# Graph attention over 8192 x 8192: pair sums of the weights, exponents dealt anew between the engines, and one exponent ahead of each maximum pass

**Profile.** The page is one execution under the profiler, slowest core; times in us unless marked ns, Lnnn a source line. Parts: engine busy times, 40 slices in busy tenths (PEclk is TensorE's granted clock), DMA queues, the critical chain, the costliest instruction groups (busy, mean ns, idle before and its releaser), DMA issues.

```text
span 1313.0 us, 21845 instructions
## 1 busy us (share of the span) xinstructions
PE 1118.7 (85%) x8864; PEld 458.6 (35%) x8864; DVE 1195.1 (91%) x1167; ACT 1081.3 (82%) x1099; POOL 227.7 (17%) x184
## 2 busy tenths in 40 slices
PE   2516777999899997999899998999889998999996
PEld 1502222333333332433334333433333333443332
DVE  6899999999899998999899998999899997888664
ACT  5868888898888988898888998898888997776664
POOL 0001111112021212112021212112021211113021
PEclk9858998999999999999999999999999999999998
DMA  9598786777567674666567675667566673330000
GB/s 256 225 353 307 291 301 230 252 248 246 192 232 250 228 270 166 251 233 248 209 228 249 230 265 183 242 244 250 196 238 243 228 269 129 129 129 17 1 13 4
DMA packets 55028, 278.24 MB, mean 212 GB/s; under 512 B 21136, under 2 KB 21136, under 8 KB 22160
## 3 DMA queue, kind: packets, MB, share of 16 engines
q1 hardware_dynamic: 53616, 272.66, 58.8%
q0 software_dynamic: 1312, 4.20, 1.1%
HBM read 274.74 MB, written 2.10 MB: 211 GB/s over the span
## 4 chain that ended last, share of the span: by engine, by line
PE 35%; DVE 33%; issue 16%; ACT 14%; DMA 1%; DVEq 0%; POOL 0%; SPq 0%; ACTq 0%; POOLq 0%
DVE dump L659 18%; PE acc L865 16%; DVE weights L703 13%; PE masked_ps L846 9%; PE dens L882 8%; ACT weights L458 4%; ACT weights L454 4%; ACT codes L444 2%; ACT shifts L498 1%; PE aux L900 1%; PE aux L813 1%; ACT u_rows L480 1%; ACT codes L412 1%; ACT masked_ps L467 1%; DMA adj_buf<-in_adj 1%
## 5 line engine op out<-in xcount | busy, mean ns | idle before, releaser
L458 ACT ACTIVATE weights<-weights,s_cols 128x1024 f32<-128x1024 f32 (+1 forms) x512 | 533.8, 1053 | 159.9 <-DVE weights L703 152.1
L703 DVE SCALAR_TENSOR_TENSOR weights<-u_rows,v_cols,masked_ps 128x1024 f32<-128x1024 f32 (+1 forms) x512 | 575.5, 1159 | 78.3 <-PE masked_ps L846 69.7
L659 DVE CUSTOM_DVE_ANT_0 dump<-s_rows,codes 128x2048 uint8<-128x2048 bf16 x256 | 599.4, 2341 | 7.2 <-ACT codes L444 5.0
L865 PE MATMUL acc<-weights,ent 128*64 128x512 f32 x2048 | 513.9, 618 | 42.5 <-ACT weights L458 28.5
L444 ACT ACTIVATE codes<-adj_buf 128x2048 fp8e4<-128x2048 int32 x196 | 371.1, 1896 | 9.6 <-DMA adj_buf<-in_adj 9.5
L846 PE MATMUL masked_ps<-shifts,codes 128*128 128x128 bf16 x4096 | 292.9, 222 | 86.5 <-ACT masked_ps L467 35.3
L846 PEld LDWEIGHTS masked_ps<-shifts,codes 128*128 128x128 fp8e4 x4096 | 235.7, 99 | 353.0 <-DVE weights L703 170.2
L882 PE MATMUL dens<-weights,ones 128*32 128x512 f32 x2048 | 273.6, 606 | 0.0
L320 POOL TENSOR_SCALAR codes<-adj_buf 128x2048 uint8<-128x2048 int32 x60 | 125.4, 2090 | 517.4 <-DVE chunk_max L659 490.7
L865 PEld LDWEIGHTS acc<-weights,ent 128*64 128x64 f32 x2048 | 123.8, 138 | 228.8 <-issue 148.6
L882 PEld LDWEIGHTS dens<-weights,ones 128*32 128x32 f32 x2048 | 40.3, 108 | 176.0 <-issue 171.1
(11 more groups left out here) (102 smaller groups left out, 297.2 us busy)
## 6 DMA issues: line engine op xcount, KB each, us to landing
adj_buf<-in_adj SPq DMA_DIRECT2D x256, 1024.0 KB, 4.8
ent<-in_L_gnn_entity_embs SPq DMA_DIRECT2D x4, 512.0 KB, 6.9
codes<-in_x SPq DMA_DIRECT2D x4, 512.0 KB, 9.5
x_tile<-in_x POOLq DMA_DIRECT2D x7, 256.0 KB, 6.3
out<-h_tile POOLq DMA_DIRECT2D x7, 256.0 KB, 4.8
x_tile<-in_x POOLq DMA_DIRECT2D x2, 128.0 KB, 4.9
out<-h_tile POOLq DMA_DIRECT2D x2, 128.0 KB, 2.8
a_sb<-in_L_gnn_a SPq DMA_DIRECT2D x2, 0.2 KB, 2.3
```

Of the source, the lines that this page charges most:

```text
L458: nc.scalar.activation(weights[:, n, cols], weights[:, n, cols], ACT.Exp, bias=s2_cols[:, j:j + 1]).then_inc(weights_ready, 1)
L659: dve.tensor_tensor_reduce(out=dump[:, :], in0=s2_rows[:, c * CH:(c + 1) * CH], in1=codes[:, code_slot(g, c), k, :].bitcast(U8), scale=1.0 ...
L703: dve.scalar_tensor_tensor(out=weights[:, n, cols], in0=u_rows[:, g % 2, 0:w], scalar=v_cols[:, j:j + 1], in1=mask_slot(s), op0=ALU.max, o ...
L865: pe.matmul(acc[odd * F:(odd + 1) * F, w], ent[:, j + odd, 0:F], weights[:, n, cols.start + w.start:cols.start + w.stop], start=(j == 0), ...
```

**Starting point.**

- time, median of 3 runs: 1316.88 us (1313.61 to 1317.82)
- profiled execution: its own time, its span: 1314.74 us, 1313.0 us
- busy: TensorE, VectorE, ScalarE, GpSimd: 1118.7, 1195.1, 1081.3, 227.7 us
- share of the chain that ended last: TensorE, VectorE, issue, ScalarE: 35%, 33%, 16%, 14%
- exponents of VectorE (L703): count, busy, idle just before: 512, 575.5 us, 78.3 us
- maximum passes (L659): count, busy, mean; read-out, mean: 256, 599.4 us, 2341 ns; 81 ns
- exponential of ScalarE (L458) of 128 x 1024, mean from 1090 to 1200 us: 1149 ns
- adjacency chunks: count, size, issue to landing: 256, 1024 KB, 4.8 us

**Reference program.**

```python
h = jnp.maximum(_layernorm(x, axis=-1), 0.0)          # x: 8192 x 64, f32
Wh = h @ W                                            # W: 64 x 64
We = entity_embs @ W                                  # entity_embs: 8192 x 64
scores = (Wh @ a1)[:, None] + (We @ a2)[None, :]      # 8192 x 8192
e = jnp.where(scores > 0, scores, 0.2 * scores)
e = jnp.where(adj > 0, e, -9e15)                      # adj: 8192 x 8192, int32
attention = jax.nn.softmax(e, axis=1)
return x + jax.nn.elu(attention @ entity_embs + h)
```

**Change tried.** Nine of the 64 steps of a middle group, in place of eight, have their exponent made by ScalarE, and 15 of the first group in place of 16. GpSimd makes no codes of the last group, and the tile of a group whose codes it makes is another one. For the last two groups GpSimd adds the weights of two steps (`add_pair`), and TensorE sums these pair sums over 4 or 8 steps at once for the denominators (`sum_pairs`) in place of each step's weights. At a group's end ScalarE copies the feature sums ahead of the first weights of the next group, and the denominators after the second, each with a wait of its own; the diagonals of the shifts are made one chunk later in the middle groups. In each chunk with two steps VectorE does the first step ahead of the maximum pass and the second behind it; before, both came behind.

```diff
--- before.py
+++ after.py
@@ -39,7 +39,7 @@
     UNIT = 2.0 ** -9
     SPREAD = 0.25
 
-    ON_ACT = {8: tuple(range(5, 64, 8)), 4: tuple(range(3, 64, 4))}
+    ON_ACT = {8: tuple(range(5, 54, 6)), 4: tuple(range(5, 64, 4))}
     PARTS = 4
     JP, TP = NJ // PARTS, NT // PARTS
 
...
@@ -186,11 +187,37 @@
         def half_tiles(g, h):
             return range(h * FT, min((h + 1) * FT, SIZES[g]))
 
+        def code_slot(g, c):
+            return (NC * g + c) % RING
+
         def weight_slot(s):
 
             g = s // NJ
             h = s // NW % 2 if HALVES[g] == 1 else 0
             return s % NW, slice(h * BANK, h * BANK + width(g))
+
+        def pooled(g):
+
+            return g >= NG - 2
+
+        def pair_count(s):
+
+            return (s - NJ * (NG - 2)) // 2 + 1
+
+        def pair_sum(s):
+
+            n = pair_count(s) - 1
+            if HALVES[s // NJ] == 2:
+                slot, tile, tiles = code_slot(NG - 1, n // 2 % 2), FT + 2 * (n % 2), 2
+            else:
+                slot, tile, tiles = code_slot(NG - 1, n // 4 % 2), FT + n % 4, 1
+            return codes[:, slot, tile:tile + tiles, :].bitcast(F32).rearrange("p a b -> p (a b)")
+
+        PAIR_STEPS = [4, 8]
+
+        def dens_by(g):
+
+            return sum(NJ // n for n in PAIR_STEPS[:g + 3 - NG])
 
         summed_by, last_user = [], []
         count, users = 0, {}
...
@@ -201,7 +228,7 @@
             last_user.append(max([users[b] for b in spots if b in users], default=None))
             for b in spots:
                 users[b] = s
-            per = 2 if halves == 2 else 4
+            per = 2 if halves == 2 or pooled(s // NJ) else 4
             if s % per == 0:
                 count += 1
             summed_by.append(count)
...
@@ -242,7 +269,7 @@
                 users[b] = s
 
         def on_pool(q):
-            return chunks[q][0] > 0 and chunks[q][2] % 4 == 3
+            return 0 < chunks[q][0] < NG - 1 and chunks[q][2] % 4 == 1
 
         pool_chunks = [q for q in range(NQ) if on_pool(q)]
         act_chunks = [q for q in range(NQ) if not on_pool(q)]
...
@@ -317,8 +341,25 @@
                     pool.wait_ge(masked, JC * (old + 1))
                 else:
                     pool.wait_ge(ln_step, 5)
+                if q == first_chunk[g] + 1:
+                    pool.wait_ge(row_step, ROW_STEPS * g)
                 pool.tensor_scalar(codes[:, code_slot(g, c), k, :].bitcast(U8), adj_buf[:, q % NA, :], 1.0, 0.0,
                                    ALU.min, ALU.max).then_inc(pool_coded, 1)
+
+            def add_pair(s):
+
+                g = s // NJ
+                pool.wait_ge(weights_ready, dve_count[s + 1])
+                n = pair_count(s) - 1
+                if g == NG - 2 and n < 4:
+                    pool.wait_ge(masked, NJ * g)
+                elif g == NG - 2:
+                    pool.wait_ge(dens_summed, (n - 4) // 2 + 1)
+                else:
+                    pool.wait_ge(dens_summed, dens_by(NG - 2) - 1 + (n - NJ // 2) // 4)
+                (n0, cols0), (n1, cols1) = weight_slot(s - 1), weight_slot(s)
+                pool.tensor_tensor(pair_sum(s), weights[:, n0, cols0], weights[:, n1, cols1],
+                                   ALU.add).then_inc(paired, 1)
 
             def load_rows(g):
                 rows = slice(first_tile[g] * P, first_tile[g + 1] * P)
...
@@ -382,21 +423,26 @@
 
 
             PLACES = {4: 0, 8: 1, 12: 2, 16: 3, 20: 4, 28: 5, 36: 6, 40: 7, 44: 8, 48: 9, 52: 10}
+
+            def beside(s):
+                g, j = s // NJ, s % NJ
+                if pooled(g) and s % 2 == 1:
+                    add_pair(s)
+                if g > 0 and j in PLACES:
+                    finish(g - 1, PLACES[j])
+                    if PLACES[j] == 10:
+                        load_rows(g)
+
             for q in range(first_chunk[1], NQ):
                 pool.wait_ge(maxed, q - 1)
                 if on_pool(q):
                     make_code(q)
                 for s in range(steps_by(q - 1), steps_by(q)):
-                    g, j = s // NJ, s % NJ
                     if s == 0:
                         load_rows(0)
-                    if g > 0 and j in PLACES:
-                        finish(g - 1, PLACES[j])
-                        if PLACES[j] == 10:
-                            load_rows(g)
-            for part in range(11):
-                finish(NG - 2, part)
-            load_rows(NG - 1)
+                    beside(s)
+            for s in range(steps_by(NQ - 1), NS):
+                beside(s)
             for part in range(11):
                 finish(NG - 1, part)
             pool.wait_ge(stored, 16 * NG)
...
@@ -475,10 +521,14 @@
 
             def copy_sums(g):
                 act.wait_ge(summed, summed_by[NJ * (g + 1) - 1])
+                nc.scalar.activation(u_rows[:, g % 2, 0:width(g)], acc[:, 0:width(g)],
+                                     ACT.Copy).then_inc(sums_copied, 1)
+
+            def copy_dens(g):
+                if pooled(g):
+                    act.wait_ge(dens_summed, dens_by(g))
                 if g > 0:
                     act.wait_ge(sums_turned, 2 * g)
-                nc.scalar.activation(u_rows[:, g % 2, 0:width(g)], acc[:, 0:width(g)],
-                                     ACT.Copy).then_inc(sums_copied, 1)
                 nc.scalar.activation(densT[:, :], dens[:, :], ACT.Copy).then_inc(sums_copied, 1)
 
             def make_exp(g):
...
@@ -499,10 +549,14 @@
                                                 scale=row_shift[:, k:k + 1])
                 last.then_inc(shifts_ready, 1)
 
+            def sooner(s):
+                if s >= NJ and s % NJ == 0:
+                    copy_sums(s // NJ - 1)
+
             def later(s):
                 g, j = s // NJ, s % NJ
                 if g > 0 and j == 1:
-                    copy_sums(g - 1)
+                    copy_dens(g - 1)
                 if g > 0 and j == 31:
                     make_exp(g - 1)
                 if g + 1 < NG and j in (41, 45) and (j - 41) // 4 < HALVES[g + 1]:
...
@@ -539,12 +594,17 @@
                     if on_act(s + 3) and not swapped(s + 3):
                         make_relu(s + 3)
                     later(s)
-                if q + 1 in first_chunk:
+
+                if q + 1 in first_chunk and chunks[q][0] in (0, NG - 2, NG - 1):
                     make_diagonals(chunks[q][0])
+                if q in first_chunk[2:NG - 1]:
+                    make_diagonals(chunks[q][0] - 1)
             for s in range(steps_by(NQ - 1), NS):
+                sooner(s)
                 make_weights(s)
                 later(s)
             copy_sums(NG - 1)
+            copy_dens(NG - 1)
             make_exp(NG - 1)
 
         @block.vector
...
@@ -700,6 +760,8 @@
                 n, cols = weight_slot(s)
                 if last_user[s] is not None:
                     dve.wait_ge(summed, summed_by[last_user[s]])
+                    if pooled(last_user[s] // NJ):
+                        dve.wait_ge(paired, pair_count(last_user[s]))
                 dve.scalar_tensor_tensor(out=weights[:, n, cols], in0=u_rows[:, g % 2, 0:w],
                                          scalar=v_cols[:, j:j + 1], in1=mask_slot(s),
                                          op0=ALU.max, op1=ALU.add).then_inc(exponent_ready, 1)
...
@@ -733,7 +795,17 @@
                 if g >= 0 and j == 19:
                     divide(g)
 
+            def make_step(s):
+                if not on_act(s):
+                    make_exponent(s)
+                later(s)
+
             for q in range(NQ):
+
+                steps = range(steps_by(q - 1), steps_by(q))
+                ahead = 1 if len(steps) == 2 and q not in first_chunk else 0
+                for s in steps[:ahead]:
+                    make_step(s)
                 take_max(q)
                 if q < PARTS:
                     centre(q)
...
@@ -748,14 +820,10 @@
                     make_consts()
                 if q + 1 in first_chunk:
                     make_shifts(chunks[q][0])
-                for s in range(steps_by(q - 1), steps_by(q)):
-                    if not on_act(s):
-                        make_exponent(s)
-                    later(s)
+                for s in steps[ahead:]:
+                    make_step(s)
             for s in range(steps_by(NQ - 1), NS):
-                if not on_act(s):
-                    make_exponent(s)
-                later(s)
+                make_step(s)
             take_dens(NG - 1)
             divide(NG - 1)
 
...
@@ -857,14 +925,30 @@
                 if s == 0:
                     pe.wait_ge(s1_step, 4)
                 if j == 0 and g > 0:
-                    pe.wait_ge(sums_copied, 2 * g)
+                    pe.wait_ge(sums_copied, 2 * g - 1)
                 for h in range(halves):
                     w = half(g, h)
                     for odd in range(2):
                         n, cols = weight_slot(s + odd)
```

(40 more changed lines are left out.)

**Forecast.** VectorE was taken to bound the middle (busy 116.77 of 120 us), TensorE from 1090 us on. Gains of 7, 7, 6 and 8 us made 28 us, less 8 us for the order: net 20 us less, 1297 us, between 1274 and 1326.

**After the run.** Run time went up by 5.9%.

The changed kernel took 1394.26 us (1392.0 to 1395.49), the kernel before, run beside it on the same chip, 1315.24 us. The ratio is 1.0594, with a 95% interval of 1.057 to 1.0619: slower by 79 us, outside the range of the forecast.

The account below looks back on a forecast made before the run.

Parts of the forecast that it names:

- 28 us won by the rearrangement: Whole kernel: one exponent less on VectorE in six groups, pair sums in the last two, earlier feature-sum copies; 28 us less.
- 8 us lost by the order: Two-step chunks: one exponent ahead of the maximum pass, one behind; 0.04 us a chunk over 192 chunks, 8 us lost.
- the margin is nearly nil: Mask chain between exponents: hand-overs included some 4.8 us against 4.85 us available; short idle times, 0.04 us a chunk.
- a way to the other side: Middle chunks: exponent waits for its mask by 0.25 us in each of 192, 48 us, ending at 1337 us; no separate chance.
- The last group: Group 8, half width: pair sums cut TensorE from about 1.93 to 1.7 us a pair, 7 us, of which 6 taken.
- Group 7: Pair sums: TensorE's pair falls from 3.87 to about 3.4 us, VectorE needs about 3.66; 7 us gained over 32 pairs.
- A middle group: ScalarE makes nine exponents, not eight: 1.28 us off VectorE per group, about 7 us over six; earlier copy 1 us a group.
- The copy of the feature sums ahead of the denominators: Head of each group: shortens TensorE's idle 2 us; 1 us taken in eight groups, 8 us.

**Why the prediction was wrong.**

The forecast was 1297 us, from 28 us won by the rearrangement and 8 us lost by the order. Measured were 1394 us.

**The main cause** is the order. With both exponents put behind the maximum pass again the changed kernel took 1314.74 us, and the order alone put into the kernel before made 1404.36 us out of 1316.28 us. The order costs 80 to 88 us. With one exponent ahead of the maximum pass, a chain over three engines that the pass used to cover is left bare: VectorE's wait for its mask grew from 5.7 to 19.5 us in a middle group, and the group from 147.1 to 161.1 us.

**The step that failed** is "the margin is nearly nil, and steps that ScalarE makes turn it into short idle times. I take 0.04 us a chunk". The sign of this term and the mechanism were right: a mask stands behind features and denominators in TensorE's list, and the exponent meets it too early. The size was ten times too small: with the order undone a middle group of 32 chunks took 148.5 us in place of 161.1 us, 0.40 us a chunk. The forecast followed the chain over one plain pair (about 4.8 us against 4.85 us) and stopped there. The chain that sets the time runs over the pair with ScalarE's own exponent: from the exponent two steps before it to the one three steps behind it, across the engines and back, 11.28 us, against 9.4 to 9.7 us of VectorE's own work; before, one more maximum pass of 2.37 us stood in that window. So VectorE idles 1.6 to 1.9 us once in three chunks, some 0.5 to 0.6 us a chunk, where with the order undone it waits 0.2 us a chunk (6.9 us in a middle group). Laying only the next mask ahead of the denominators took 1.0 us off the chain and 47.5 us off the kernel (1346.73 us). The forecast had also named a way to the other side, an exponent that waits 0.25 us in each chunk and 1337 us in all; it was the right one and still too short. Of the cost, 32 us are left with that mask laid ahead, and what they consist of stays open.

**The rearrangement**, forecast at 28 us less, gave nothing: 1314.74 us against 1316.28 us. Its terms, from the ends of the groups in the kernel with the order undone:
- The last group fell from 68.2 to 60.2 us, 8.0 us less where 6 us were forecast. Right, and for the reason given: without the pair sums it took 69.0 us.
- Group 7 was to win 7 us and lost 5.7 us (137.3 against 131.7 us; 6.4 us to the end of the last feature sums). The sum took the maximum pass with its read-out at its old 2.37 us. Beside GpSimd's pair sums the pass itself takes 3464 ns in place of 2285 ns, 16.5 us over 14 passes. TensorE was spared its 18 us of matmuls, but the fuller engine is now VectorE, busy for 126.8 us of 137, where before TensorE was busy for 126.75 us of 131. Without the pair sums the pass took 2284 ns and the group 133.4 us, in a single run.
- A middle group was to win about 2 us, by one exponent less and the earlier copy, and lost 1.4 us (148.5 against 147.1 us). The exponent of 1.28 us did go, but over the five groups VectorE's waits for masks grew from 5.7 to 6.9 us a group, and its maximum passes from a mean of 2300 to 2340 ns, 1.3 us a group. In the whole kernel 22 passes overlapped GpSimd's making of codes in place of 15, and such a pass took about 3.0 us against 2.28 us in the clear. That the longer waits come from ScalarE's exponents, every six steps in place of every eight, is likely and not shown.
- The copy of the feature sums ahead of the denominators, put at 8 us in eight groups, won nothing. The head of a middle group no longer waits for the copy of the denominators but for ScalarE's weights: 2.22 us with the order undone, where it was 1.6 to 2.05 us before. In the changed kernel it is 1.13 us in most groups, without shortening them; and in the middle groups VectorE is the fuller engine, so that a gap of TensorE's was not worth its length there.
- The first two groups ended 6.8 us sooner (359.2 against 366.0 us; 5.4 us to the end of the last feature sums, of which 5.1 us lie ahead of the end of the first group), which the forecast hardly had; its cause was not looked for. That the gains of the last group and the first two and the losses of the others cancel to within some 2 us is chance.

**What to carry to other kernels.**

In a ring of engines that each work in order, reordering one list moves its demands, and the other lists may have to move with it. Follow the chain from one buffer's use to its next over the longest period of the pattern, here three chunks with ScalarE's step in them, and compare it with the engine's own work in that window. An engine that is 97% busy may owe this to one long instruction that happens to cover the others' chain. And work given to an idle engine is priced with what it does to the instructions of its neighbour, not only with what it takes off a third engine.

**What the runs showed of the hardware.**

VectorE's maximum pass, which reads two operands from SBUF, and GpSimd's additions of weights, which read SBUF too, hold each other up: beside the additions the pass takes 3464 ns in place of 2284 ns on average, and an addition 3126 ns, where one that the pass did not hold up took 2390 ns. VectorE's exponents, with one operand in PSUM, are untouched (1271 ns against 1276 ns). The timeline of group 7, with the pair sums and both exponents behind the pass:

```profile
1178.67 6.76 POOL L361 TENSOR_TENSOR codes<-weights 128x1024 f32<-128x1024 f32 x2 [0.84 <-ACT weights L504]
1179.72 3.49 DVE L719 CUSTOM_DVE_ANT_0 dump<-s_rows,codes 128x2048 uint8<-128x2048 bf16 x1
```

The pass starts 1.05 us into the first addition and takes 1.2 us more than its 2.28 us alone; two additions take 6.76 us where one that started ahead of the pass, later on, took 2.39 us. The waiting stands in the busy time of both engines, and no row calls it a wait: that is how group 7 shows VectorE busy for 126.8 of 137 us and is still no faster. The Trainium skill, "SBUF — State Buffer", section "Who interferes with whom", says that a VectorE instruction with two SBUF inputs contends with a GpSimd instruction that reads SBUF, that one with at most one SBUF input outside the 2-port modes does not, and that only the pair of ports which the two engines share causes contention, as an exclusive lock. The trace agrees in all three: 2284 against 3464 ns, 1276 against 1271 ns, and a delay of 1.2 us where by the 2.39 us of a free addition 1.34 us of it were left.
